# Moving the base subtraction from ScalarE to VectorE in the sums by source, and reordering VectorE's step

### Which function is being tuned?

```python
flow_in = jnp.concatenate([xn[col], edge_attr], axis=-1)

def direction(mask, w1, b1, g1, be1, w2, b2, g2, be2):
    attn = _masked_softmax(logits, mask[:, None])
    h = attn * flow_in
    h = _block(h, w1, b1, g1, be1)
    h = _block(h, w2, b2, g2, be2)
    h = jnp.where(mask[:, None], h, 0.0)
    return jax.ops.segment_sum(h, row, num_segments=n)

flow_t2d = direction(row > col, ...)
flow_d2t = direction(row < col, ...)
flow_total = jnp.concatenate([flow_t2d, flow_d2t], axis=1)
```

### What was edited?

ScalarE's step now holds only its half of the load, for the group at hand, as SyncE's does; it no longer computes anything in this stage. VectorE computes the same difference (key minus base, times -1) for the group two ahead, then adds the sums of the group one behind, then makes the one-hots of the group two ahead. Before, the one-hots came ahead of the addition. Buffers, banks and the sizes of all transfers stay.

```diff
--- before.py
+++ after.py
@@ -2337,27 +2337,14 @@
 
             @block.scalar
             def _(act):
-                act.sem_inc(S["rel"], CREDIT)
-
-                def load(k):
+                def step(at):
+                    k = at(0)
+
                     act.wait_ge(S["sums"], k.back4)
                     act.dma_start(row[64:P, k.h4, :, :].rearrange("p j c -> p (j c)"),
                                   rows[k.span(1), 64:P].rearrange("a p f -> (a p) f")).then_inc(in_[k.h4], 16)
 
-                def relative(k):
-                    act.wait_ge(in_[k.h4], k.landed(2))
-
-                    act.wait_ge(S["hot"], k.back4)
-                    nc.scalar.activation(rel[:, k.h4, :], row[:, k.h4, :, H], ACT.Identity,
-                                         bias=a.baseB[:, k.span(1)], scale=-1.0).then_inc(S["rel"], 1)
-
-                def step(at):
-                    if at(0):
-                        relative(at(0))
-                    if at(3):
-                        load(at(3))
-
-                passes(act, step, ahead=3)
+                passes(act, step)
 
             @block.vector
             def _(dve):
@@ -2368,8 +2355,15 @@
                 nc.vector.tensor_copy(win[:], a.win0[:]).then_inc(s_win, 1)
                 dve.wait_ge(s_win, 3)
                 dve.wait_ge(s_init, 2)
-                for n in ("hot", "added"):
+                for n in ("rel", "hot", "added"):
                     dve.sem_inc(S[n], CREDIT)
+
+                def relative(k):
+                    dve.wait_ge(in_[k.h4], k.landed(2))
+
+                    dve.wait_ge(S["hot"], k.back4)
+                    nc.vector.tensor_scalar(rel[:, k.h4, :], row[:, k.h4, :, H], a.baseB[:, k.span(1)], -1.0,
+                                            ALU.subtract, ALU.mult).then_inc(S["rel"], 1)
 
                 def one_hots(k):
                     dve.wait_ge(S["rel"], k.done)
@@ -2390,9 +2384,11 @@
                     if at(-1):
                         begin = dve.value_load(win[0:1, at(-1).span(1)], min_val=0, max_val=NP - AWIN)
                     if at(2):
-                        one_hots(at(2))
+                        relative(at(2))
                     if at(-1):
                         add_sums(at(-1), begin)
+                    if at(2):
+                        one_hots(at(2))
 
                 count = dve.value_load(a.passes[0:1, 0:1], min_val=1, max_val=NBIN)
                 with dve.Fori(0, count) as p:
```

### What does the profiler show before the change?

One profiled execution on the slowest core, in us unless ns is written; L12 is line 12 of the kernel. 1 busy time (PEld: TensorE's weight loads), 2 busy tenths in 40 slices (PEclk: granted clock), 3 DMA queues, 4 the chain that ended last, 5 costly groups with the idle time before them and its releaser, 6 DMA issues. The chain is left out here.

```text
span 7341.3 us, 151131 instructions
## 1 busy us (share of the span) xinstructions
PE 5346.7 (73%) x39221; PEld 4522.2 (62%) x39221; DVE 4976.8 (68%) x18021; ACT 2182.0 (30%) x5581; POOL 3299.3 (45%) x3304
## 2 busy tenths in 40 slices
PE   4998998355555667877774594999999999744443
PEld 2777777244444436666662354999999989644443
DVE  4888887555555437777775686999999999722223
ACT  1000000100000010000000593877787777500000
POOL 1777775277777407777760001444444444300000
PEclk7999999665556658999997557999999999855555
DMA  1333333122222202222231233444444444322221
GB/s 54 88 83 87 86 88 65 27 62 62 63 63 63 38 11 62 64 66 66 66 60 39 80 88 74 125 125 125 124 125 125 125 125 124 89 62 62 62 61 49
DMA packets 405001, 571.18 MB, mean 78 GB/s; under 512 B 110481, under 2 KB 246218, under 8 KB 404830
## 3 DMA queue, kind: packets, MB, share of 16 engines
q1 hardware_dynamic: 244766, 287.21, 14.8%
q0 software_dynamic: 143872, 255.90, 13.8%
q10 hardware_dynamic: 16320, 27.59, 1.1%
HBM read 497.49 MB, written 72.78 MB: 78 GB/s over the span
## 5 line engine op out<-in xcount | busy, mean ns | idle before, releaser
L557 POOL DMA_INDIRECT e_rows<-table_dram,e_idx x1632 | 1598.3, 979 | 567.9 <-issue 507.3
L1995 POOL DMA_INDIRECT message_rows_dram<-x_row,x_pidx x816 | 837.1, 1026 | 1059.8 <-ACT x_row L2082 859.4
L770 POOL DMA_INDIRECT e_rows<-table_dram,e_idx x816 | 819.1, 1004 | 248.5 <-issue 246.0
L2045 PE MATMUL bank<-x_w,x_hid 128*128 128x128 f32 x6528 | 832.1, 276 | 5.8 <-ACT x_hid L2090 5.8
L2045 PEld LDWEIGHTS bank<-x_w,x_hid 128*128 128x128 f32 x6528 | 811.6, 192 | 24.9 <-ACT x_hid L2090 6.3
L813 PE MATMUL bank<-e_rows,e_hot 128*128 128x160 f32 x1632 | 456.4, 453 | 488.9 <-DMA e_rows<-table_dram,e_idx 242.6
L627 PE MATMUL bank<-e_hot,e_prod_v 128*96 128x96 f32 x4896 | 798.1, 273 | 0.0
L622 PE MATMUL bank<-e_hot,e_prod_s 128*128 128x128 f32 x3264 | 729.4, 307 | 69.0 <-DVE l_acc_x L690 44.7
L2327 PE MATMUL bank<-a_hot,a_row 128*128 128x128 f32 x1632 | 417.2, 437 | 484.4 <-DVE a_acc L2386 461.2
L577 ACT ACTIVATE e_hid<-bank 128x256 f32<-128x256 f32 x408 | 156.4, 383 | 1960.9 <-PE bank L600 1951.4
L669 DVE TENSOR_TENSOR e_prod_s<-bank,e_rows 128x128 f32<-128x128 f32 x1632 | 460.0, 282 | 377.2 <-DMA e_rows<-table_dram,e_idx 376.4
(11 more groups left out here) (400 smaller groups left out, 10635.7 us busy)
## 6 DMA issues: line engine op xcount, KB each, us to landing
x_ea<-in_attr64T SPq DMA_DIRECT2D x408, 128.0 KB
x_scaled<-attn_rows_dram SPq DMA_DIRECT2D x408, 128.0 KB
e_rows<-table_dram,e_idx POOLq DMA_INDIRECT x2448, 2.6
a_row<-message_rows_dram ACTq DMA_DIRECT2D x204, 132.0 KB, 3.0
a_row<-message_rows_dram SPq DMA_DIRECT2D x204, 132.0 KB, 2.6
e_attr<-in_attr64T SPq DMA_DIRECT2D x408, 64.0 KB
g_wide<-low_rows_dram SPq DMA_DIRECT2D x204, 128.0 KB, 3.0
x_attn_wide<-attn_rows_dram SPq DMA_DIRECT2D x408, 64.0 KB
```

The source lines that it names most:

```text
L557: nc.gpsimd.indirect_dma_start(rows[:, k.h4, j, :], None, t.table, bass.IndirectOffsetOnAxis(ap=idx[:, k.h4, j:j + 1], axis=0)).then_inc(r ...
L770: nc.gpsimd.indirect_dma_start(rows[:, k.h4, j, :], None, t.table, bass.IndirectOffsetOnAxis(ap=idx[:, k.h4, j:j + 1], axis=0)).then_inc(r ...
L1995: nc.gpsimd.indirect_dma_start(a.rows, bass.IndirectOffsetOnAxis(ap=pidx[:, k.h2, j:j + 1], axis=0), row[:, k.h2, j, :], None).then_inc(se ...
L2045: nc.tensor.matmul(o[:, s * O:(s + 1) * O], hid[:, s, c, e], w2[:, s, c, :], start=(j % 2 == 0 and s == 0 and c == 0), stop=False, skip_gr ...
```

### What were the times without the change?

| | us |
|---|---|
| median of 3 runs (7316.58 to 7324.79) | 7320.57 |
| profiled execution's own time | 7343.05 |
| its span | 7341.3 |
| TensorE busy | 5346.7 (73%) |
| VectorE busy | 4976.8 (68%) |
| ScalarE busy | 2182.0 (30%) |
| GpSimd busy | 3299.3 (45%) |
| one-hots of this stage (line 2377), first to last start | 6389.2 to 7264.7 |

### Did it help?

Faster: a run takes 7.0% less time than it did.

The changed kernel takes 6807.12 us (median of 4 runs, 6805.35 to 6807.9) against 7321.91 us (7316.58 to 7324.79): a ratio of 0.9297 with a 95% interval of 0.9281 to 0.9313, 515 us less. The forecast was 6860 us, with a range of 6770 to 6950 us.

The account below looks back on a forecast made before the run. TensorE at its lower clock was to bound the sums by source at 2.15 us a group: 7320.6 - 876 + 439 = 6883 us. With the full clock near 6770 us, it put 6860 us between, range 6770 to 6950 us.

Parts of the forecast that it names:

- a chain that ran through every group: Sums by source, 204 groups: matmuls, ScalarE's issue and subtraction, VectorE's one-hots and addition set 4.29 us a group, 876 us.
- takes the issue and the subtraction out of this chain: Sums by source: ScalarE's load issue (0.50 us) and relative positions (0.30 us) no longer delay each group's matmuls.
- The forecast's likeliest case: Sums by source: TensorE at clock 0.50 becomes the limit, 2.05 us, 2.15 with gaps; stage 439 us, kernel 6883 us.
- the full clock: Nearly full TensorE may regain its clock: matmuls near 1.04 us, three-group loop about 1.6 us, kernel near 6770 us.
- the loop over three groups: Subtraction waits for a load started after sums k-2: 5.75 us, 1.9 a group; about 1.6 at full clock.
- VectorE's own step: Sums by source: VectorE's subtraction, addition and one-hots were counted as about 1.13 us of work a group.
- The feared case: Landings of 11 us under doubled traffic: loop 13.8 us over three groups, 4.6 each, kernel 7383 us; slower 0.02.

### Why the forecast held, and where it was off

The forecast was 6860 us, in a range of 6770 to 6950; 6807.12 us was measured against 7321.91 before.

**The main cause, as forecast: a chain that ran through every group was broken.** Before, the matmuls of a group could start only after the matmuls of the last one, then ScalarE's load issue (0.50 us), its subtraction (0.30 us), VectorE's one-hots (0.69 us) and its addition (0.28 us), 4.3 us a group, with TensorE idle for 2.2 to 2.6 us of them. After, a group takes 1.76 us, and the stage 358.2 us where it took 875.5 us: 517 us, the whole gain of 515 us. A part of it came with TensorE's clock, which rose from 0.50 to 0.97 and more once the chain was gone. No run separates the two. As an estimate, the loop that holds the changed kernel would take, with matmuls of 2.05 us in place of 1.16, (5.18 + 0.89) / 3 = 2.02 us a group, and TensorE itself 2.05 us, so about 0.3 us a group or 60 us of the 517 are the clock's, and the rest is the chain's.

**What of the change broke it: either half alone.** The chain needed two queues in an unlucky order: ScalarE's, where the subtraction for the group two on stood behind a load's wait for the last sums, and VectorE's, where the addition that frees a bank stood behind the one-hots which need that subtraction. The forecast spoke of the first ("takes the issue and the subtraction out of this chain") and gave the reordering on VectorE no share of its own. With VectorE's order changed alone the kernel took 6900.81 us, against 7331.91 us for the kernel before, timed beside it; with VectorE's old order and the subtraction moved, 6890.06 us; with the subtraction left on ScalarE, the old order on VectorE and the loads issued by SyncE, 6919.41 us. So it was not ScalarE's work and not its speed that cost 400 us and more, but its place in the queue. In the Trainium skill, "PSUM — Partial Sum Buffer", section "Engine vs sequencer instructions", ScalarE's and VectorE's queues are strictly first in, first out; the trace before agrees, as each subtraction follows the load issue by 0.69 to 1.04 us though its own data had landed about 6 us or more before.

**The step that failed: which limit comes next.** The forecast's likeliest case was a TensorE that stays at its lower clock and is the limit itself, with 2.05 us of matmuls and 2.15 us a group. The traces show TensorE at 0.97 to 1.00 of its clock nearly throughout, where it was 0.50 before; a group's matmuls took 1.13 to 1.16 us, and TensorE was busy 65 to 67% of the time. At the lower clock 204 groups of 2.15 us would have been 439 us; the stage took 358 us. The forecast named the full clock as a possibility, at 6770 us, but for a TensorE that is nearly full, and here it came with a third of the time idle. It put its number between the two, 90 us above the figure for the full clock; the time came out 37 us above that figure, because of the sum below. The 53 us by which the forecast was too high are what is left of two errors that partly cancel; that it lies this near is in part luck.

**A sum that was too small: the loop over three groups.** The forecast had this loop, at the full clock, at 1.6 us a group: sums done, the load into the buffer that they free, subtraction, addition, and the matmuls three groups on. It was there and it was the limit, at 5.18 us for three groups or 1.73 us each in the stretch looked at. Three terms were short: matmuls 1.16 us and not 1.04; from the end of the sums to the subtraction 3.39 us and not 3.18; from the subtraction's start to the next matmul 0.63 us and not 0.51, mainly because the subtraction took 0.229 us where another operation of its 128x4 shape, taken for its price, had 0.155. That this loop was the limit is shown by making it one of four groups, with subtraction and one-hots one group ahead: the stage fell from 358.2 to 313.1 us and the kernel from 6807.12 to 6777.72 us, and subtractions that start within 0.2 us of their load's landing fell from 82 of 158 to 22 of 182. What holds that kernel, at 1.54 us a group, is VectorE's own step. The forecast had counted 1.13 us of work in it; in that kernel's trace the step takes 1.4 to 1.5 us, and 1.9 us once in four groups.

**The feared case did not come.** Landings were to grow to 11 us for the kernel to be slower. At 153 GB/s (the forecast had 125), and at 176 with one group ahead, the median landing stayed at 2.6 us on one queue and 3.0 to 3.1 on the other, where it was 2.6 and 3.0 us at 62 GB/s before. The Trainium skill, "DMA: Bandwidth & Descriptors", section "Anatomy of one DMA — SWDGE (gpsimd) path", puts a fixed 2.0 us or so, whatever the size, under a transfer issued by GpSimd. These loads go through SyncE and ScalarE and are all of 132 KB, so no run here shows a fixed part.

### What carries over to other kernels?

When every engine of a loop is half idle, follow one group's chain through the queues and ask at each step which instruction stands behind which wait: an addition that frees a buffer should not stand behind work for a later group that isn't ready, and a computation should not stand behind a load's wait for a free buffer. Here the chain needed two queues to close, and either edit alone brought over 430 us, where both together brought 515; where that is so, the cheaper edit may bring most of it. Then count over how many groups the next loop runs and divide: here preparing two groups ahead was worse than one, since with four buffers the loop that runs through a load of 3 us then closes after three groups and not after four. And when a trace names what ended a wait, check how long that had been done: with only VectorE's order changed, one wait behind a load issue went under three names.

### What did the runs show of the hardware beyond what I expected?

- The clock returned with TensorE busy only 65 to 67% of a stretch, and the same busy share went with different clocks: 66% with 0.74 to 0.78 where only VectorE's order was changed, 67% with 0.74 to 0.76 where SyncE issued all loads, 65 to 69% with 0.80 to 0.88 under the old order, 65 to 67% with 0.97 to 1.00 in the changed kernel. A lower clock makes the same matmuls longer, and so the busy share alone does not tell the level; why the clock held in one and not in the others was not isolated.
- On VectorE two operations of 128x4 elements cost 155 ns and 229 ns. The dearer one is another operation, reads every 132nd element of its rows and takes a scalar for each partition; which of these makes the difference was not tried.
- VectorE's loop, unrolled four times, costs time once a turn: with subtraction and one-hots one group ahead, 0.7 us or more passed between the one-hots and the next subtraction in 46 of 182 groups, and 0.2 to 0.3 us in most of the others.
